# Masked attention: three of four exp groups as a VectorE subtraction and one ScalarE exp, reciprocals in two goes, mixture products in dead attention tiles

### What does this kernel compute?

```python
x = x + L0_xattn(ctx, layernorm(x), ...)           # 16 heads of 64; queries from x, keys from ctx and x
x = x + L0_ffn(layernorm(x), choice_w, w1, w2)     # 8 experts, each takes its 16 best tokens of a batch
x = x + L1_xattn(layernorm(x), ctx, ctx, group_prob, mask, ...)
x = x + L1_ffn(layernorm(x), Wr, Wg, Wu, Wd, Sg, Su, Sd)

def L1_xattn(query, key_in, value, group_prob, mask, ...):   # 16 heads of 8
    logits = einsum('bhqd,bhkd->bhqk', q, k) / sqrt(dh)
    logits = logits + ((1.0 - mask) * -1000000000.0)[:, None]
    attn = softmax(logits, axis=-1) * group_prob[:, None]
    return einsum('bhqk,bhkd->bhqd', attn, v) @ wo_k + wo_b  # after the heads are joined

def L1_ffn(x, Wr, Wg, Wu, Wd, Sg, Su, Sd):                    # 16 experts of 64, 2 for each token
    shared = silu(x @ Sg) * (x @ Su) @ Sd
    probs = softmax(x @ Wr); top 2 of 16 kept as weights cw
    routed = sum over experts e of (silu(x @ Wg[e]) * (x @ Wu[e]) @ Wd[e]) * cw[:, e]
    return routed + shared
```

### What was edited?

Of the four score groups of a half, only group 0 keeps its eight ScalarE exps of 64 columns, each with its own bias and, in this group, a sum read from the accumulator. Before, groups 0, 1 and 2 had eight exps each (sums by accumulator in groups 0 and 2, by VectorE in group 1), and only group 3 was a VectorE subtraction and one exp of 512 columns. Now groups 1, 2 and 3 are. Their sums come from VectorE. The exps have three buffers instead of two and the maxima four, so several waits go. The reciprocals of groups 0 to 2 are taken in one instruction, those of group 3 in a second; GpSimd spreads them in two copies instead of four. The mask product of group 2 is a step of its own (`as:24`). The second of the two gathered-token copies of the expert choice moves from VectorE to ScalarE. The nine mixture products of a half have a buffer each, most of them in attention tiles that are no longer read. The order lists of four engines are new; the tensor list has 63 zero matmuls in `idle` steps instead of 73. The list lines below are those of the tensor list from the end of the first attention on.

```diff
         if k == 13:
-            act.wait_ge(*self.s_g.at(1))
-            act.activation(self.xg[:, :, 0, :], bank[3][:, 0:E0 * SLOTS].rearrange("p (e k) -> p e k", e=E0), ACT.Copy
-                           ).then_inc(self.s_ga.sem, 1)
+            for t in range(HT):
+                act.wait_ge(*self.s_g.at(t + 1))
+                act.activation(self.xg[:, :, t, :], bank[(3, 7)[t]][:, 0:E0 * SLOTS].rearrange("p (e k) -> p e k", e=E0),
+                               ACT.Copy).then_inc(self.s_ga.sem, 1)
...
-        if k == 13:
-            dve.wait_ge(*self.s_g.at(2))
-            dve.tensor_copy(self.xg[:, :, 1, :], bank[7][:, 0:E0 * SLOTS].rearrange("p (e k) -> p e k", e=E0)
-                            ).then_inc(self.s_gv.sem, 1)
...
         self.qx = sb("queries", [P, HB, 2, S])
-        self.nmax, self.zsum, self.rz = ([sb(f"{n}{i}", [P, 2 * HB]) for i in range(2)]
-                                         for n in ("neg_max", "exp_sum", "exp_rsum"))
-        self.ex = [sb(f"exp{i}", [P, 2 * HB, S]) for i in range(2)]
+        self.nmax = [sb(f"neg_max{i}", [P, 2 * HB]) for i in range(NJ)]
+        self.zsum, self.rz = (sb(n, [P, HB, NJ, 2]) for n in ("exp_sum", "exp_rsum"))
+        self.ex = [sb(f"exp{i}", [P, 2 * HB, S]) for i in range(NJ - 1)]
         self.rzx = sb("exp_rsum_channels", [P, HB, P])
         self.s_zt, self.s_ztc = sem("s_zt"), sem("s_ztc")
         self.s_q, self.s_qx = sem("s_q"), sem("s_qx", 2)
         self.s_s, self.s_mn = sem("s_s", 2), sem("s_mn", NJ)
-        self.s_sub = sem("s_sub")
+        self.s_sub = sem("s_sub", NJ - 1)
         self.s_e = sem("s_e", NJ)
-        self.s_sum = sem("s_sum", NJ // 2)
-        self.s_rz, self.s_rx = sem("s_rz", NJ), sem("s_rx", NJ)
+        self.s_sum = sem("s_sum", NJ - 1)
+        self.s_rz, self.s_rx = sem("s_rz", 2), sem("s_rx", 2)
         self.s_bo = sem("s_bo")
...
                 pe.wait_ge(*self.choice.s_yc.at(1))
-            for r in range(NJ - 1):
+            for r in range(NJ - 2):
                 self.mask(pe, r)
+        if k == self.FIRST + NJ * self.PARTS:
+            if self.half:
+                pe.wait_ge(*self.choice.s_oh.at(HT))
+            else:
+                pe.wait_ge(self.pc.s_x, NT)
+            self.mask(pe, NJ - 2)
         if k == 9:
...
-            i = r % 2
+        if r == 0:
             if half == 0:
-                if r < NJ - 1:
-                    act.wait_ge(*self.s_mn.at(r + 1))
-                if 2 <= r < NJ - 1:
-                    act.wait_ge(*self.s_t.at(r - 1))
-                    act.wait_ge(*self.s_rz.at(r - 1))
-            if r == NJ - 1:
-                if half == 0:
-                    act.wait_ge(*self.s_sub.at(1))
-                    act.activation(self.ex[i][:], self.ex[i][:], ACT.Exp, scale=-1.0).then_inc(self.s_e.sem, 1)
-                return
+                act.wait_ge(*self.s_mn.at(1))
             for j in range(half * HB, half * HB + HB):
-                e = act.activation(self.ex[i][:, j, :], bank[r][:, j * S:(j + 1) * S], ACT.Exp,
-                                   bias=self.nmax[i][:, j:j + 1], scale=-1.0,
-                                   accum_out=None if i else self.zsum[i][:, j:j + 1])
+                e = act.activation(self.ex[0][:, j, :], bank[0][:, j * S:(j + 1) * S], ACT.Exp, bias=self.nmax[0][:, j:j + 1],
+                                   scale=-1.0, accum_out=self.zsum[:, j // 2, 0, j % 2:j % 2 + 1])
             if half:
                 e.then_inc(self.s_e.sem, 1)
+        elif r is not None and half == 0:
+            act.wait_ge(*self.s_sub.at(r))
+            act.activation(self.ex[r % (NJ - 1)][:], self.ex[r % (NJ - 1)][:], ACT.Exp, scale=-1.0).then_inc(self.s_e.sem, 1)
 
     def vector(self, dve, k):
         r = self.chunk(k, 1)
         if r is not None:
             dve.wait_ge(*self.s_s.at(1 if r < NJ - 1 else 2))
-            if r >= 2:
-                dve.wait_ge(*self.s_e.at(r - 1))
-            dve.tensor_reduce(self.nmax[r % 2][:], self.banks[r][:].rearrange("p (j s) -> p j s", j=2 * HB), AX,
-                              ALU.min).then_inc(self.s_mn.sem, 1)
+            dve.tensor_reduce(self.nmax[r][:], self.banks[r][:].rearrange("p (j s) -> p j s", j=2 * HB), AX, ALU.min
+                              ).then_inc(self.s_mn.sem, 1)
         r = self.chunk(k, 2)
-        if r == NJ - 1:
+        if r:
             dve.wait_ge(*self.s_mn.at(r + 1))
-            dve.wait_ge(*self.s_t.at(r - 1))
-            dve.wait_ge(*self.s_sum.at(r // 2))
-            dve.tensor_tensor(self.ex[r % 2][:], self.banks[r][:].rearrange("p (j s) -> p j s", j=2 * HB),
-                              self.nmax[r % 2][:].unsqueeze(2).to_broadcast((P, 2 * HB, S)), ALU.subtract
+            if r == NJ - 1:
+                dve.wait_ge(*self.s_t.at(1))
+            dve.tensor_tensor(self.ex[r % (NJ - 1)][:], self.banks[r][:].rearrange("p (j s) -> p j s", j=2 * HB),
+                              self.nmax[r][:].unsqueeze(2).to_broadcast((P, 2 * HB, S)), ALU.subtract
                               ).then_inc(self.s_sub.sem, 1)
         r = self.chunk(k, 4)
-        if r is not None:
-            i = r % 2
+        if r:
             dve.wait_ge(*self.s_e.at(r + 1))
+            dve.tensor_reduce(self.zsum[:, :, r, :], self.ex[r % (NJ - 1)][:].rearrange("p (b i) s -> p b i s", b=HB), AX, ALU.add
+                              ).then_inc(self.s_sum.sem, 1)
             if r >= 2:
-                dve.wait_ge(*self.s_rx.at(r - 1))
-            if i:
-                dve.tensor_reduce(self.zsum[i][:], self.ex[i][:], AX, ALU.add).then_inc(self.s_sum.sem, 1)
-                dve.wait_ge(*self.s_sum.at(r // 2 + 1))
-            dve.reciprocal(self.rz[i][:], self.zsum[i][:]).then_inc(self.s_rz.sem, 1)
+                dve.wait_ge(*self.s_sum.at(r))
+                part = self.groups(r)
+                dve.reciprocal(self.rz[:, :, part, :], self.zsum[:, :, part, :]).then_inc(self.s_rz.sem, 1)
+
+    @staticmethod
+    def groups(r):
+
+        return slice(0, NJ - 1) if r == NJ - 2 else slice(NJ - 1, NJ)
 
     def gpsimd(self, pool, k):
         G = self.G
@@ -1220,11 +1216,13 @@
             pool.tensor_tensor(part, part, G["rows"][:, 1:2, :].to_broadcast((P, HT, D)), ALU.add
                                ).then_inc(self.s_bo.sem, 1)
         r = self.chunk(k, 4)
-        if r is not None:
-            pool.wait_ge(*self.s_rz.at(r + 1))
-            pool.tensor_copy(self.rzx[:, :, 32 * r:32 * r + 32].rearrange("p b (i e) -> p b i e", i=2),
-                             self.rz[r % 2][:].rearrange("p (b i) -> p b i", b=HB).unsqueeze(3).to_broadcast((P, HB, 2, 2 * DH1))
-                             ).then_inc(self.s_rx.sem, 1)
+        if r is not None and r >= 2:
+            part = self.groups(r)
+            count = 2 * (part.stop - part.start)
+            pool.wait_ge(*self.s_rz.at(r - 1))
+            pool.tensor_copy(self.rzx[:, :, 32 * part.start:32 * part.stop].rearrange("p b (i e) -> p b i e", e=2 * DH1),
+                             self.rz[:, :, part, :].rearrange("p b r i -> p b (r i)").unsqueeze(3)
+                             .to_broadcast((P, HB, count, 2 * DH1))).then_inc(self.s_rx.sem, 1)
 
 
...
-                                  self.scores.ex[r % 2][:, 2 * b:2 * b + 2].rearrange("p i s -> p (i s)"), G["ident"])
+                                  self.scores.ex[r % (NJ - 1)][:, 2 * b:2 * b + 2].rearrange("p i s -> p (i s)"), G["ident"])
...
 
+def pieces(*tiles):
+
+    flat = [x[:].rearrange(form) for x, form in tiles]
+    return [x[:, i * HT * P:(i + 1) * HT * P] for x in flat for i in range(2)]
+
...
+        self.prod = (room + [sb(f"prod{i}", [P, HT * P])[:] for i in range(BLOCKS - len(room))])[:BLOCKS]
         self.s_zh, self.s_zl = sem("s_zh"), sem("s_zl")
...
             dve.wait_ge(*self.s_si.at(m + 1))
-            if m >= self.RING:
-                last = m - self.RING
-                dve.wait_ge(*(self.mixture.s_hd.at(last) if last else self.mixture.s_d.at(1)))
-            dve.tensor_tensor(self.prod[m % self.RING][:],
+            dve.tensor_tensor(self.prod[m],
                               self.G.bank[self.banks[m % len(self.banks)]][:, HT * P:2 * HT * P], self.silu[m % 2][:],
...
-        "ec0:12 pc:121 pc:109 pc:129 ec0:14:16 pc:137 ec0:17:18 kv:1 ec0:20 idle7:5 ec1:2 kv:2 ec1:4 idle7:4 "
-        "as0:0 idle7:3 as0:2 ec1:8 as0:4 as0:9 ec1:10 idle7:5 ec1:12 idle6:5 keep:0 idle5:1 ao0:0 ec1:14:16 "
-        "idle5:1 ec1:17:18 ao0:4 idle5:2 ec1:20 idle5:4 ao0:6 idle5:3 ao0:8 idle5:1 as1:4 as1:0 ao0:12 as1:2 "
-        "ao0:10 ao0:14 idle4:1 as1:9 idle4:2 ao0:16 idle4:12 ao1:0 idle4:2 mx0:0 ao1:4 idle4:1 mx0:2 idle4:5 "
-        "mg0:0 idle4:3 mg0:3 idle4:1 ao1:6 ao1:8 ao1:12 idle4:1 mg0:6 mx0:9:10 mg0:9 ao1:10 mx0:11 ao1:14 mg0:12 "
+        "ec0:12 pc:121 pc:109 ec0:14 pc:129 ec0:15:16 pc:137 ec0:17:18 ec0:20 idle7:3 ec1:2 idle7:4 ec1:4 kv:1:2 "
```

(29 more changed lines are left out.)

### What did one profiled run look like?

One profiled execution on the slowest core, in us unless ns is written; L12 is line 12 of the kernel. 1 busy time (PEld: TensorE's weight loads), 2 busy tenths in 40 slices (PEclk: granted clock), 3 DMA queues, 4 the chain that ended last, 5 costly groups with the idle time before them and its releaser, 6 DMA issues.

```text
span 155.1 us, 4771 instructions; the slowest of 8 cores (153.9 to 155.1 us)
## 1 busy us (share of the span) xinstructions
PE 146.6 (95%) x1541; PEld 122.1 (79%) x1541; DVE 100.9 (65%) x297; ACT 85.3 (55%) x323; POOL 42.7 (28%) x61
## 2 busy tenths in 40 slices
PE   5779999999999999999999999999998999999992
PEld 1349799998999998878997555876765798999982
DVE  1575899667564449477156475796568787858572
ACT  3045459857936677675431377861667933187310
POOL 1200522463402344625403340311703451100000
PEclk9999999999999999999999999999999999999999
DMA  4999995000000000000003970000000000000000
GB/s 90 222 292 281 292 367 232 0 4 0 4 0 0 6 2 2 4 0 4 0 4 100 248 246 7 4 0 4 0 4 2 0 0 2 4 2 0 4 34 34
DMA packets 3815, 9.71 MB, mean 63 GB/s; under 512 B 720, under 2 KB 1360, under 8 KB 3536
## 3 DMA queue, kind: packets, MB, share of 16 engines
q1 hardware_dynamic: 3792, 9.41, 20.5%
HBM read 9.15 MB, written 0.26 MB: 61 GB/s over the span
## 4 chain that ended last, share of the span: by engine, by line
PE 80%; DVE 6%; DMA 5%; issue 4%; ACT 1%; SPq 1%; POOL 1%; DVEq 0%; ACTq 0%; POOLq 0%
PE bank L401 10%; PE bank L1417 9%; PE bank L346 8%; PE bank L335 8%; PE bank L429 6%; PE bank L817 5%; DMA wqk<-in_wqk 5%; PE bank L415 5%; PE bank L1486 5%; PE bank L444 5%; PE bank L1275 3%; PE bank L929 3%; PE bank L949 2%; PE bank L1264 2%; PE bank L1289 1%
## 5 line engine op out<-in xcount | busy, mean ns | idle before, releaser
L487 ACT ACTIVATE pc_exp<-bank,pc_neg_max 128x128 f32<-128x128 f32 x64 | 22.8, 376 | 6.8 <-DVE pc_neg_max L605 6.7
L649 POOL TENSOR_TENSOR pc_probs<-pc_exp,pc_exp_rsum 128x512 f32<-128x512 f32 x16 | 16.6, 1040 | 32.7 <-DVE pc_exp_rsum L612 28.6
L817 PE MATMUL bank<-zero 128*128 128x512 bf16 x74 | 19.8, 380 | 0.0
L401 PE MATMUL bank<-pc_kvT,pc_q 128*128 128x128 f32 x128 | 16.9, 276 | 0.2 <-issue 0.2
L401 PEld LDWEIGHTS bank<-pc_kvT,pc_q 128*128 128x128 f32 x128 | 15.9, 191 | 1.3 <-issue 0.9
L522 DVE COPY pc_v<-bank 128x512 f32<-128x512 f32 x16 | 11.0, 687 | 9.1 <-PE bank L346 9.0
L1181 ACT ACTIVATE at_exp<-bank,at_neg_max 128x64 f32<-128x64 f32 x48 | 13.1, 345 | 2.6 <-DVE at_neg_max L1193 2.6
L605 DVE TENSOR_REDUCE pc_neg_max<-bank 128x4 f32<-128x512 f32 x16 | 11.0, 687 | 4.7 <-PE bank L401 4.7
L487 ACT ACTIVATION_READ_ACCUMULATOR pc_exp<-bank,pc_neg_max 128x1 f32 x64 | 13.8, 215 | 0.0
L1427 ACT ACTIVATE mg_silu<-bank 128x256 f32<-128x256 f32 x18 | 6.6, 386 | 11.6 <-PE bank L1417 7.0
L498 ACT ACTIVATE pc_probsT<-bank 128x512 f32<-128x512 f32 x16 | 9.5, 604 | 3.9 <-PE bank L415 3.8
(11 more groups left out here) (186 smaller groups left out, 365.8 us busy)
## 6 DMA issues: line engine op xcount, KB each, us to landing
w<-in_w SPq DMA_DIRECT2D x2, 1024.0 KB, 13.5
wqk<-in_wqk SPq DMA_DIRECT2D x4, 384.0 KB, 7.4
wg<-in_wg SPq DMA_DIRECT2D x1, 576.0 KB, 5.5
wu<-in_wu SPq DMA_DIRECT2D x1, 576.0 KB, 7.9
wd<-in_wd SPq DMA_DIRECT2D x1, 576.0 KB, 8.8
kv<-in_kv SPq DMA_DIRECT2D x2, 256.0 KB, 6.4
wv<-in_wv SPq DMA_DIRECT2D x1, 512.0 KB, 9.4
wout<-in_wout SPq DMA_DIRECT2D x1, 512.0 KB, 10.3
```

The source lines that it names most:

```text
L401: mm = pe.matmul(bank[c % 2][:, k * P:(k + 1) * P], self.q[:, b, h:h + 2, :], self.kvT[:, b, :], start=True, stop=True)
L487: e = act.activation(self.ex[i][:, k, :], bank[i][:, k * P:(k + 1) * P], ACT.Exp, bias=self.nmax[i][:, k:k + 1], scale=-1.0, accum_out=sel ...
L649: pool.tensor_tensor(self.pn[n % 2][:], self.ex[n % 2][:], self.rz[n % 2][:].unsqueeze(2).to_broadcast((P, 4, P)), ALU.mult).then_inc(self ...
L817: pe.matmul(self.bank[:], zero[:, 0:P], zero[:], start=True, stop=True)
```

### What were the times without the change?

| | before |
|---|---|
| median of 3 runs | 158.03 us (156.93 to 159.56) |
| profiled execution, time | 156.63 us |
| profiled execution, span of the slowest core | 155.1 us |
| spans of the 8 cores | 153.9 to 155.1 us |
| busy TensorE matmul / VectorE / ScalarE / GpSimd | 146.6 / 100.9 / 85.3 / 42.7 us |
| share of the chain that ended last: TensorE / VectorE / DMA / issue | 80% / 6% / 5% / 4% |

### What happened to the run time?

The kernel with the change takes 155.72 us (median of 20 runs), the kernel before, on the same chips, 157.68 us (median of 20 runs). In some executions of either kernel a core runs part of the time at a lower granted clock, whatever the kernel; these are in the medians and not in the ratios, and where too few others are left no ratio is given.

What follows compares the result with a forecast made beforehand. It took TensorE to bound the kernel near its end. Ten zero matmuls less, 2.7 us, cut to 1.8 us for waits, with ScalarE's saving not added: 158.0 - 1.8 = 156.2 us, range 153.8 to 158.8 us.

Steps and rivals of the forecast that it cites:

- The place: End of the kernel, TensorE busy 10.00 of 10.00 us: the gain is what the start of this dense stretch moves forward.
- The price of ten zero matmuls: TensorE's lists: 63 zero matmuls instead of 73, at 0.27 us each, ten worth 2.7 us.
- what turns into waits: Some of the ten removed zero matmuls become TensorE waits for VectorE, so 1.8 us is taken instead of 2.7 us.
- the freed ScalarE time: Attention of both halves: ScalarE at least 6 us less, about 3 us per half, of which roughly half survives.
- The two engines' sums: Whole kernel: ScalarE at least 6 us less over both halves, VectorE about 2.4 us net more.
- The products without a ring: Mixture products: they remove a wait that costs little while TensorE is full; given nothing.
- The strongest way to the other side: VectorE's added 2.4 us delays norms and half 1's top-k, zero matmuls become waits, dense stretch some 2 us later: 160 us.

### Why was the prediction right, and where it was not?

The prediction was 156.2 us, from 158.0 us less 1.8 us; measured were 155.72 us, and 157.68 us for the kernel before, 1.96 us apart.

*The place.* It said that TensorE bounds the end of the kernel, and that the gain is how far the start of that dense stretch moves forward. This held. The stretch from the slot product of the second half's expert choice (the placing of its tokens, at 93 us) to the mixture's first gate product, the middle stretch, fell from 27.6 to 25.7 us, 1.9 us. It left out that the mixture, too, holds zero matmuls: five before, three after, and it is 0.5 us shorter. On cores 0 to 3 after, and on all cores before, the slot product itself comes at 92.9 to 93.4 us and at 92.2 to 93.4 us, so nothing is gained ahead of it, and by medians 0.5 us is lost: 1.9 + 0.5 - 0.5 is, within rounding, the measured difference.

*The price of ten zero matmuls.* It took 2.7 us (0.27 us each, a mean that takes in the last one of each group at its full modelled length: one alone is 0.38 us in the timeline, five are 1.25 us) less what turns into waits: 1.8 us. They cost 0.216 us each where they were taken out. Eight of the ten stood in the two stretches that got shorter, and none of these became a wait, 1.7 us; the two ahead of the slot product did turn into a wait of 0.5 us for a norm, which is gone with them put back. Two other waits ahead of it, 0.9 us for an output copy and 0.7 us for the values, instead of 0.3 and 0.2 us, stay even then and belong to the new order. In the middle stretch TensorE's idle time fell from 0.70 to 0.25 us besides. With ten zero matmuls put back into the changed kernel it took 0.9973 of the time of before (0.9931 to 1.0015), and the change 0.9884: the middle stretch was 1.2 to 1.3 us longer for six of them, the mixture 0.5 to 0.6 us for two. That is the main cause of the measured outcome: TensorE carries out eight zero matmuls less on its chain, and the regrouped exps together with the new order keep waits from taking their place. That the forecast of 1.8 us came so close to the measured 1.96 us is in part luck: its price of a zero matmul was too high, no row gave the 0.9 us that it took off for waits, and it had neither the waits that shrink nor the 0.5 us lost ahead of the slot product.

*What made them removable.* The prediction took the freed ScalarE time (3 us for each half, half of which would survive VectorE's added work) and the shorter lists for two views of one gain. This is the step that was too loose: neither is a gain alone. With the new code on the old lists the kernel took 1.0214 of the time before: TensorE still ran its zero matmuls, and its idle time in the middle stretch rose from 0.7 to 2.1 us. With the old code and the second half's expert choice moved ahead, five zero matmuls less, the middle stretch grew by 0.4 us, because VectorE waited 0.95 and 0.58 us for exps. With the new code and the same moves it fell by 0.6 us. With the change's own lists and the exps of groups 1 and 2 split again, TensorE waited 2.24 us ahead of the scatter product (which brings the experts' outputs back to their tokens), and the middle stretch was only 0.3 us shorter than before, and on three cores longer. Whether the kernel before would have borne a few zero matmuls less outside the wait for the gathered tokens, with nothing else changed, was not run.

*The two engines' sums.* VectorE was to have 2.4 us more: it has (100.7 to 103.1 us). ScalarE was to have at least 6 us less and has 4.4 us less (85.0 to 80.6 us). The exps with their accumulator reads fell from 14.4 to 8.7 us, 5.7 us; the two gathered copies that moved to it add 0.7 us and were counted only as VectorE's relief; the last 0.7 us was not traced.

*The products without a ring* were given nothing. With the ring put back alone the kernel took 0.9873 of the time before, the same as the change. Except for the first buffer, which a TensorE step frees, VectorE's own steps that free a buffer already stand ahead of those that wait for it.

*The strongest way to the other side*, that VectorE's added work falls in front of the norms and the removed zero matmuls become waits, is real: it is what the old lists do with the new code (28.6 us in the middle instead of 27.6 us). The new lists avoid it. In half 0 they hold group 3's subtraction back until half 1's layer norm has its statistics, so VectorE works where it stood idle for 0.96 us before; group 3's exp starts at 105.5 us instead of 104.5 us, and TensorE still does not wait for it.

### What carries over to other kernels?

Where a tuned order pads an engine with filler work, ask of a change that shortens another engine's work how many fillers it lets you drop, and drop them in the same step: unloading an engine while the order stays can even cost time. An in-order engine that waits for one chain holds up every other chain behind it in its list, so cheap steps of the urgent chain go ahead of a wait, and the things waited for must be short. Cut the span at instructions that every variant has: here a stretch between two of them repeated within 0.1 us on eight cores, where the totals of four runs gave no ratio.

### What did the runs show of the hardware?

Eight short exps cost far more than one long one over the same 512 columns: 1.78 us for eight of 64 columns (without reads of the accumulator) against 0.63 us. In the trace after, ScalarE instructions that read SBUF take 302 ns for 128 columns, 417 ns for 256, 516 ns for 384 and 628 ns for 512: each 128 columns add about 0.11 us, and some 0.19 us of each, by this estimate, does not shrink with the columns. The Trainium skill ("VectorE: DVE Perf Modes", "The TRN2 errata — SBUF-src ops pay a fixed extra latency per instruction") says that VectorE and ScalarE pay an extra fixed cost for each instruction that reads from SBUF. These rows agree in kind that a part of the cost is fixed. The short exps read PSUM, and take 319 ns each for 64 columns.

The same wait of TensorE did not cost every core the same. With the exps of groups 1 and 2 split into eight each again, and the change's lists kept, TensorE of every core waits 2.2 to 2.3 us ahead of the scatter product of the second half's expert choice. Two cores in equal windows (us; then busy us and instructions of TensorE, its weight loads, VectorE, ScalarE and GpSimd; then granted clock, DMA share, GB/s), core 2 first:

```profile
101.00:104.00 3.00, 0.87 (x8) 0.63 (x6) 1.25 (x4) 2.32 (x14) 0.50 (x1) 0.98 0.00 0
104.00:106.00 2.00, 1.89 (x9) 1.86 (x10) 1.04 (x2) 0.00 (x0) 0.00 (x0) 0.50 0.00 0
106.00:108.00 2.00, 2.00 (x19) 1.02 (x17) 1.52 (x7) 0.00 (x0) 0.02 (x1) 0.67 0.03 8
```

Then core 0:

```profile
101.00:104.00 3.00, 1.07 (x11) 0.83 (x8) 1.24 (x4) 2.52 (x15) 0.35 (x1) 1.00 0.00 0
104.00:106.00 2.00, 1.64 (x13) 1.29 (x16) 1.67 (x4) 0.00 (x0) 0.15 (x1) 1.00 0.00 0
106.00:108.00 2.00, 2.00 (x22) 1.20 (x19) 1.62 (x6) 0.09 (x1) 0.71 (x1) 1.00 0.04 8
```

After the wait core 2's granted clock is 0.50, that is 1.2 GHz, and the scatter product takes 2.04 us instead of 1.13 us; core 0 stays at 1.00, 2.4 GHz. Three of the eight cores fell and have a stretch from the slot product to the first gate product that is 1.5 to 1.6 us longer. In each of the eight executions of this variant three to six cores have a mean granted clock of 0.976 to 0.989; in the 17 of the kernel before on the same chip it was none, one or two. The Trainium skill ("TensorE: Matmul & The Clock Gate", "What's actually happening") says that the throttled state is the default and that activity releases it. This trace agrees in so far as the clock fell only on cores that had just waited, and came back to 1.00 with TensorE busy; five cores waited as long and stayed at 1.00. So the remaining zero matmuls may well be needed for the clock. How few of them it would bear was not tried.
